# A decoder layer on one core: no two value steps nearer than two FFN products, all attention steps placed anew

**Profile.** How to read it: one execution, slowest core, us unless ns; L and a number is a source line. 1 busy time by engine, 2 the same in 40 slices (tenths; PEclk the granted TensorE clock), 3 DMA queues, 4 the chain that set the end, 5 groups by cost and what they waited for, 6 DMA issues and landing times.

```text
span 1595.9 us, 42228 instructions
## 1 busy us (share of the span) xinstructions
PE 1496.0 (94%) x16902; PEld 1215.1 (76%) x16902; DVE 860.2 (54%) x1754; ACT 977.1 (61%) x1732; POOL 1132.3 (71%) x956
## 2 busy tenths in 40 slices
PE   4479999999899999999999999999999999999996
PEld 3357878788788887888778787887878788787875
DVE  3245565645557474565646455564555646455543
ACT  2345757656576665657656575765657566665753
POOL 5555777868578685767858676786867768686776
PEclk8579999999999999999999999999999999999998
DMA  4311121211112121111202112120111212111010
GB/s 107 111 37 35 37 47 34 57 35 43 42 28 57 35 56 29 45 47 28 57 28 53 39 39 41 33 63 29 44 42 37 47 34 58 29 38 44 28 38 22
DMA packets 145334, 69.93 MB, mean 44 GB/s; under 512 B 90866, under 2 KB 126708, under 8 KB 145140
## 3 DMA queue, kind: packets, MB, share of 16 engines
q1 hardware_dynamic: 143904, 66.80, 16.6%
q10 hardware_dynamic: 1236, 0.44, 0.1%
HBM read 55.35 MB, written 11.83 MB: 42 GB/s over the span
## 4 chain that ended last, share of the span: by engine, by line
PE 91%; issue 4%; POOL 2%; DVE 1%; ACT 1%; ACTq 0%; DMA 0%; POOLq 0%; DVEq 0%
PE ring L598 15%; PE ring L599 15%; PE ring L600 15%; PE y_ps L598 8%; PE y_ps L600 7%; PE y_ps L599 7%; PE pair L532 7%; PE pair L441 6%; PE pair L450 1%; PE pair L543 1%; PE pair L550 1%; PE pair L580 1%; PE pair L562 1%; PE pair L568 1%; PE pair L470 1%
## 5 line engine op out<-in xcount | busy, mean ns | idle before, releaser
L1099 POOL TENSOR_TENSOR hL<-sh,hH 128x512 fp32r<-128x512 f32 x512 | 659.0, 1293 | 329.8 <-ACT hH L781 328.9
L996 DVE TENSOR_TENSOR sh<-sh,ring 128x512 f32<-128x512 f32 x512 | 350.4, 685 | 378.4 <-PE ring L600 266.0
L794 ACT ACTIVATE sh<-ring 128x512 f32<-128x512 f32 x512 | 305.9, 598 | 387.9 <-PE ring L600 385.4
L598 PE MATMUL ring<-x2H,wH 128*128 128x512 f32 x1024 | 428.3, 418 | 4.2 <-DVE x2L L946 3.7
L599 PE MATMUL ring<-x2L,wH 128*128 128x512 f32 x1024 | 404.7, 395 | 0.1
L600 PE MATMUL ring<-x2H,wL 128*128 128x512 f32 x1024 | 404.7, 395 | 0.0
L781 ACT CAST hH<-sh 128x512 fp32r<-128x512 f32 x512 | 313.5, 612 | 1.1 <-DVE sh L996 1.1
L598 PEld LDWEIGHTS ring<-x2H,wH 128*128 128x128 f32 x1024 | 195.4, 191 | 48.6 <-issue 9.7
L600 PEld LDWEIGHTS ring<-x2H,wL 128*128 128x128 f32 x1024 | 194.9, 190 | 43.7
L599 PEld LDWEIGHTS ring<-x2L,wH 128*128 128x128 f32 x1024 | 195.8, 191 | 38.7 <-issue 4.7
L598 PE MATMUL y_ps<-hH,wH 128*128 128x512 f32 x512 | 217.3, 424 | 3.3 <-POOL hL L1099 2.1
(11 more groups left out here) (130 smaller groups left out, 1632.6 us busy)
## 6 DMA issues: line engine op xcount, KB each, us to landing
cwb<-cwd SPq DMA_DIRECT2D x128, 256.0 KB, 3.3
x_in<-in_x SPq DMA_DIRECT2D x16, 256.0 KB, 3.0
v_loc<-vS SPq DMA_DIRECT2D x64, 64.0 KB, 1.8
Vst<-v_loc SPq DMA_DIRECT2D x128, 32.0 KB, 1.9
out<-yo SPq DMA_DIRECT2D x16, 256.0 KB, 3.7
v_atr<-vS SPq DMA_DIRECT2D x48, 64.0 KB, 2.0
Vst<-v_loc SPq DMA_DIRECT2D x192, 8.0 KB, 1.7
Vst<-v_atr SPq DMA_DIRECT2D x128, 24.0 KB, 2.1
```

The costliest lines, as they stand in the source:

```text
L598: nc_pe.matmul(dst, wH[(slice(None), *w)][:, a:a + P], rh, start=start, stop=False)
L794: sc.activation(sh[:, n % 4, :], ring[2 * (NCH * f + n) % 3][:, :], ACT.Silu).then_inc(silu_ready, 1)
L996: ve.tensor_tensor(sh[:, n % 4, :], sh[:, n % 4, :], ring[(2 * (NCH * f + n) + 1) % 3][:, :], ALU.mult)\
L1099: po.tensor_tensor(hL[:, n % 4, :], sh[:, n % 4, :], hH[:, n % 4, :].bitcast(F32), ALU.subtract)\
```

**Old kernel.**

| | before |
|---|---|
| median of three runs | 1597.39 us (1594.48 to 1598.89) |
| profiled execution, its own time | 1597.9 us |
| span of the profile | 1595.9 us |
| mean granted TensorE clock | 0.962 |
| PE busy | 1496.0 us, 94% |
| ACT busy | 977.1 us, 61% |
| POOL busy | 1132.3 us, 71% |
| DVE busy | 860.2 us, 54% |
| chain that ended last | PE 91%, issue 4%, POOL 2% |

**Computes.**

```python
x = _layernorm(x + attn(x))          # _linear(local_out + atrous_out, Wo, bo)
x = _layernorm(x + xattn(x, ctx))    # softmax(q k^T * scale) v, one head of 128
# FFN, E = 8 experts, F = 512
g = einsum('bsh,ehf->ebsf', x, w_gate)
u = einsum('bsh,ehf->ebsf', x, w_up)
h = silu(g) * u
expert_out = einsum('ebsf,efh->ebsh', h, w_down)
out = einsum('ebsh,bse->bsh', expert_out, cw)   # cw: router times gating, normalised
x = _layernorm(x + out)
```

**Modification.** All entries of `AT` are placed anew under the rule that between any two value steps on TensorE at least two FFN products stand. No instruction is added, taken away or changed in size; only the order of each engine's instructions differs.

```diff
--- before.py
+++ after.py
@@ -102,24 +102,24 @@
 
 
 AT = {
-    "PE": {("xt",): (0, 0), ("qk",): (1, 0), ("vn",): (2, 0), ("sc_last",): (2, 2), ("sc", 0): (4, 1),
-        ("sc", 1): (4, 1), ("sc", 2): (7, 1), ("sc", 3): (7, 1), ("av", 0, 0, 0): (11, 1), ("av", 0, 0, 1): (11, 1),
-        ("av", 0, 1, 0): (12, 0), ("av", 0, 1, 1): (12, 0), ("av", 1, 0, 0): (14, 0), ("av", 1, 0, 1): (14, 1),
-        ("av", 1, 1, 0): (14, 2), ("av", 1, 1, 1): (14, 2), ("kv",): (14, 2), ("wo",): (15, 1), ("x1t",): (18, 2),
-        ("qx",): (19, 1), ("sx",): (20, 0), ("pt",): (21, 2), ("ax",): (23, 1), ("x2t",): (27, 0), ("rt",): (28, 0)},
-    "ACT": {("xt",): (0, 0), ("kp",): (1, 0), ("qk",): (1, 1), ("vn",): (1, 2), ("exps", 0): (6, 2),
-        ("exps", 1): (10, 1), ("oc",): (13, 0), ("kv",): (15, 0), ("ln1",): (17, 1), ("x1t",): (18, 2),
-        ("qx",): (19, 1), ("ex",): (20, 0), ("pt",): (22, 1), ("ln2",): (25, 2), ("x2t",): (26, 1),
-        ("cw",): (28, 2), ("th",): (29, 2)},
-    "DVE": {("qk",): (0, 2), ("k2",): (1, 0), ("sc_last",): (3, 1), ("sm", 0): (5, 0), ("rs", 0): (6, 1),
-        ("sm", 1): (8, 0), ("tr", 0): (9, 2), ("rs", 1): (11, 0), ("tr", 1): (13, 0), ("ot",): (14, 0),
-        ("wo",): (15, 2), ("sx",): (20, 0), ("pt",): (21, 0), ("ax",): (23, 1), ("rt",): (27, 1), ("cw2",): (28, 1),
-        ("tl",): (30, 1)},
-    "POOL": {("xt",): (0, 2), ("qe_last",): (1, 2), ("qe", 0): (2, 1), ("qe", 1): (2, 1), ("qe", 2): (4, 0),
-        ("qe", 3): (6, 1), ("nm", 0): (7, 1), ("nm", 1): (10, 2), ("pow1",): (15, 2), ("x1t",): (20, 0),
-        ("pow2",): (23, 2)},
-    "SP": {("xl",): (0, 2), ("vs",): (1, 0), ("vd", "L", 0): (1, 1), ("vd", "L", 1): (3, 1), ("vd", "A", 0): (6, 2),
-        ("vd", "A", 1): (7, 2), ("st",): (19, 2), ("cs",): (30, 1)}}
+    "PE": {("xt",): (0, 1), ("qk",): (1, 0), ("vn",): (1, 0), ("sc_last",): (3, 1), ("sc", 0): (3, 2),
+        ("sc", 1): (3, 2), ("sc", 2): (7, 1), ("sc", 3): (7, 1), ("av", 0, 0, 0): (11, 1), ("av", 0, 0, 1): (12, 0),
+        ("av", 0, 1, 0): (12, 2), ("av", 0, 1, 1): (13, 1), ("av", 1, 0, 0): (14, 0), ("av", 1, 0, 1): (14, 2),
+        ("av", 1, 1, 0): (15, 1), ("av", 1, 1, 1): (16, 0), ("kv",): (16, 1), ("wo",): (16, 2), ("x1t",): (19, 1),
+        ("qx",): (19, 2), ("sx",): (20, 0), ("pt",): (21, 2), ("ax",): (23, 1), ("x2t",): (27, 1), ("rt",): (28, 0)},
+    "ACT": {("xt",): (0, 2), ("qk",): (1, 0), ("vn",): (1, 2), ("kp",): (2, 2), ("exps", 0): (6, 1),
+        ("exps", 1): (10, 1), ("oc",): (15, 2), ("kv",): (16, 1), ("ln1",): (18, 0), ("x1t",): (18, 1),
+        ("qx",): (19, 1), ("ex",): (20, 2), ("pt",): (22, 1), ("ln2",): (26, 1), ("x2t",): (27, 2),
+        ("cw",): (28, 0), ("th",): (29, 2)},
+    "DVE": {("qk",): (0, 1), ("k2",): (1, 1), ("sc_last",): (3, 0), ("sm", 0): (4, 0), ("rs", 0): (6, 1),
+        ("sm", 1): (8, 0), ("tr", 0): (9, 2), ("rs", 1): (11, 0), ("tr", 1): (12, 0), ("ot",): (15, 2),
+        ("wo",): (16, 1), ("sx",): (19, 1), ("pt",): (22, 0), ("ax",): (23, 2), ("rt",): (27, 2), ("cw2",): (28, 1),
+        ("tl",): (31, 0)},
+    "POOL": {("xt",): (0, 2), ("qe_last",): (2, 0), ("qe", 0): (2, 0), ("qe", 1): (2, 1), ("qe", 2): (4, 2),
+        ("qe", 3): (5, 2), ("nm", 0): (7, 2), ("nm", 1): (10, 0), ("pow1",): (16, 2), ("x1t",): (20, 0),
+        ("pow2",): (24, 2)},
+    "SP": {("xl",): (0, 0), ("vs",): (1, 0), ("vd", "L", 0): (2, 2), ("vd", "L", 1): (4, 2), ("vd", "A", 0): (6, 2),
+        ("vd", "A", 1): (7, 1), ("st",): (19, 2), ("cs",): (28, 1)}}
 
 
 def steps_of(engine):
```

**After the run.** The kernel now needs 1.1% less time.

| | before | after |
|---|---|---|
| median | 1595.93 us (four runs) | 1579.38 us (1576.86 to 1581.66, four runs) |
| ratio after to before | | 0.989, 95% interval 0.9871 to 0.991 |
| profiled execution, its own time | 1597.9 us | 1581.66 us |
| span of the profile | 1595.9 us | 1579.8 us |
| mean granted TensorE clock | 0.962 | 0.972 |

What follows compares the result with a forecast made beforehand. TensorE was taken to bound the kernel, with only clock to gain: minus 15 us for clock, plus 10 for waits, plus 3 for small-large matmul changes, minus 2 in sum. Forecast 1595 us, range 1582 to 1607.

Steps and rivals of the forecast that it cites:

- the start of its sum: In the stage read, TensorE runs FFN products of 0.70 us without waiting for another engine; only clock can be gained.
- The missing term: TensorE's pauses inside or behind value steps, waiting for its own instructions; the prediction put them at nothing.
- The clock: Behind value steps and kv: clock falls to 0.50, about ten losses of 1.7 us; spacing removes most, minus 15 us.
- The waits: TensorE waits for ScalarE at x1t, qx and sx: 0.2, 0.2, 0.3 us, 0.7 us a stage, plus 10 us over 15.
- Changes between small and large matmuls: On TensorE over the run: more switches between small and large matmuls may add 3 us.
- The longer stages: TensorE's added time per stage over 15 stages: waits plus 10 us and more small-large matmul changes plus 3 us.

**Why the prediction was wrong.**

It forecast 1595 us, within the noise of no change; the kernel took 1579.4 us. The step that failed is the start of its sum: that in a stage of the kernel before only clock could be won.

- **The missing term, and the main cause.** The prediction said that TensorE ran one product after another in the stage that it read, with no wait for another engine, so that new places gain nothing by themselves and only clock could be won. But TensorE lost 30.3 us in 28 pauses of up to 2.3 us, inside or right behind the value steps, while it waited for its own instructions. The trace showed them as idle time with the note "issue", and as groups of small matmuls broken in two; the prediction put them at nothing. Each value step is 64 to 72 recorded matmuls with as many weight loads, issued in 0.77 to 0.90 us. All pauses lie where a block of 256 instructions of TensorE's stream ends, and all end 1.19 to 1.70 us after the transfer of the next block has ended. Where two pauses followed one block apart, blocks came 3.6 to 4.4 us apart in five of six cases. After the change a step and two products use up 256 instructions in about 4.1 us, instead of 2.8 for a pair of steps and two products, and the pauses fall from 30.3 to 3.95 us. In a kernel that leaves out the value product and has few long matmuls in place of its many short ones, in the old places and on the same narrow tiles, no pause and no dip of the clock was left, and the time fell from 1594 to 1563 us; with the same replacement in the new places it was 1596 us, 33 us more. The change wins only because of the many instructions.
- **The clock.** Forecast: minus 15 us, since most dips of the granted clock behind the value steps would go. Measured: all went, 17.0 us. The reason given was that value steps and kv stand close together. What the runs show is that dips go with pauses: before, each of the nine dips stood behind a pause of 1.0 us or more, though not each such pause had a dip behind it; with only the first four value steps spread, and the last four and kv as close as before, pauses fell to 8.6 us and the loss to 1.7 us, in one dip behind a pause of 2.0 us. With the value steps of the change set in pairs again, one dip stood behind a wait of 1.5 us for ScalarE, so the pause need not be one for instructions. The Trainium skill, "TensorE: Matmul & The Clock Gate", Part 1, says that the clock follows how busy the engine has been; the trace agrees, the 0.50 stands behind the pauses. A pause alone, without short narrow matmuls around it, was not tried, so whether those help to bring the dip about stays open.
- **The waits.** Forecast: 0.2, 0.2 and 0.3 us a stage on TensorE at x1t, qx and sx, 10 us in all. Measured in a stage: 0.23, 0.15 and 0.25 us. This step held. Missed were a fourth wait of 0.18 us at the transposes of the second norm's output (x2t), and that steps after such a wait run longer (sx 0.91 instead of 0.80 us, qx 0.56 instead of 0.46, the transposes 0.05 each). Together with the three waits that is 1.1 us a stage.
- **Changes between small and large matmuls.** Forecast: 3 us in all. A stage has 23 such changes after instead of 20. Without pauses and dips a stage grew by 1.80 us (91.06 to 92.86); without the 1.1 us of waits and longer steps, 0.7 us are left, some 10 us over 15 stages. If all that is left is due to the three more changes, which is a remainder and no measurement, this term was sized too small, by a factor of three.

The balance over 15 stages: pauses minus 26.4, clock minus 17.0, longer stages plus 15 times 1.80, or plus 27.0; together minus 16.4 us. The span fell by 16.1 us. The longer stages were put at 13 us, so two errors partly cancelled: without the pauses, the sum of what was measured would have been a slower kernel, by 10 us.

The gain was not in placing everything anew. With only the first four value steps spread by two products, and all other steps left in their old places, the kernel took 1567.25 us, 12.1 us less than with the whole change: it keeps most of the gain, and its shortest stage is 91.42 us instead of 92.86. And with the change's own value steps set in pairs again, four products between pairs, it took 1579.4 us as well: 19 us more of pauses and dips, and 20 us less of changes between small and large matmuls.

**What to carry to other kernels.**

Idle time of the bounding engine that is noted as "issue", in the midst of many small instructions, can be time and not a gap of the record: count whether records are missing, divide the place where the engine stops by the block of instructions, and see whether a transfer of instructions ended just before it went on, before you look for another cause. Count instructions for each microsecond of a stretch, not only columns, and spread those that are many and short between those that are few and long, or make them fewer. Move only the steps that crowd each other: what else is shifted can cost on the way the slack that other engines needed.

**What was not expected of the hardware.**

- TensorE can outrun its own instructions. Restarts one block of 256 instructions apart were 3.6 to 4.4 us apart in five of six cases, and each came 1.19 to 1.70 us after the transfer of a block had ended, while 256 instructions of paired value steps with two products between the pairs are issued in about 2.8 us.
- A fall of the granted clock to 0.50 behind such a pause costs more on top: in the kernel before 17.0 us in nine such falls, beside 30.3 us of pauses.
- An undisturbed stage repeats within 0.01 us (92.06 to 92.07 us over 14 stages with few long matmuls in the old places). Here scatter between stages of the same work was itself a sign of pauses: before, they took 91.06 to 98.32 us.
